# Unread rows' numbers written with the fill of a slot table, three gate buffers, another order of the last batches, and half of one batch's score sums on TensorE

### What does this kernel compute?

```python
xn = layernorm(x)
# branch s: attention among the 16 heads of one position, head size 8, once for each of 4096 positions
q = xn @ Wq + bq ; k, v = split of (xn @ Wdown + bdown) @ Wup + bup     # 16 heads x 8
att = softmax(einsum('bthd,btgd->bthg', rope(q), rope(k)) / sqrt(8))
s = einsum('bthg,btgd->bthd', att, v) @ Wout + bout
# branch g: causal attention over the 8 batches at a position, then a mixture of experts
h1 = xn + causal_attention(layernorm(xn) * w + b) @ proj
probs = softmax(layernorm(h1) @ router) ; two of 8 experts a token, capacity 1280 slots an expert
fc2 = gelu(slots @ w1[e]) @ w2[e]                   # 1280 x 128 -> 1280 x 256 -> 1280 x 128
g = h1 + sum of the two experts' rows, each times its gate
return x + s * silu(g)
```

### What was edited?

1. *Fill.* POOL writes the piece that is filled in (now `empty`, ten quarters for each half of the experts): zeros, and in place 1 the number of an unread row, from `dump`. It does so at the start of its program, behind the loads of the constants. SP fills with 20 DMAs, and a second choice's `told` is reduced by the number that its slot already holds. `read_slots` loses its three instructions for empty slots. The experts are taken in the order 0, 4, 1, 5, 2, 6, 3, 7.
2. *Buffers.* Gates and numbers have three buffers. `read_slots(e)` waits for what expert e-3 left; the wait for the landing of e-2's scatters stands ahead of e's scatters.
3. *Batch 1.* PE sums the first half of the score products only, into bank 0; DVE reduces the second half itself.
4. *End.* ACT does `exponentials(6)` and `exponentials(7)` directly behind the experts. DVE does `differences(7)` before `totals(6)`, and `normalize(6)` after `values(7, 1)`. PE does `sum_values(6, 0)` before the tail sums of batches 0 to 3, and `sum_values(6, 1)` after them. Batches 6 and 7 have their tail sums on DVE (`row_sum`). `gates(7)` stands between ACT's two last copies.

```diff
-PE_SCORES, SCORE_BANK = 1, (0, 7)
+PE_SCORES, SCORE_BANK = 1, 0
+ORDER = [i // 2 + i % 2 * (E // 2) for i in range(E)]
+FIRST_EMPTY = 3
-EXPONENTIAL_AFTER = {0: 3, 2: 4, 7: 6}
+EXPONENTIAL_AFTER = {0: 3, 2: 4}
-TAIL_BANKS = 4
-LAST_TURNED, LAST_OUT = (6, 0), (1, 2)
+TAIL_BANKS, PE_ROWS = 4, 6
+LAST_TURNED, LAST_OUT = (6, 0), (2, 3)
...
-            sp.wait_ge(W["zero_done"], 1)
-            for k in range(CT):
-                sp.dma_start(slots_d[k * E * P:(k + 1) * E * P, :].rearrange("(p a) d -> p a d", p=P),
-                             zeros.broadcast_to([P, E, ROW])).then_inc(W["zero_out"], 16)
+            sp.wait_ge(W["empty_made"], 1)
+            for par in range(2):
+                for a in range(CT):
+                    sp.dma_start(slots_d[0:SLOTS, :].rearrange("(r e a p) d -> p r a e d", r=2, a=CT, p=P)[:, par, a],
+                                 empty[:, par, a:a + 1, :].broadcast_to([P, E // 2, ROW])).then_inc(W["zero_out"], 16)
...
+            less = mrow("dev2", 0, TT).rearrange("p (a s) -> p a s", s=S)
+            of_end = tmp1[:].rearrange("p (a s) -> p a s", s=S)
+            step(V.scalar_tensor_tensor(less, of_end, 2.0 * CAP, token_row(dump[:, 1], 0, TT), ALU.mult, ALU.subtract))
+            step(V.scalar_tensor_tensor(less, of_end, float(E // 2), less, ALU.is_le, ALU.add))
...
-            for k in range(TOPK):
-                i = V.tensor_scalar(told[k], token_row(dump[:, k], 0, TT), float(1 - SLOTS), None, ALU.add)
+            V.tensor_scalar(told[0], token_row(dump[:, 0], 0, TT), float(1 - SLOTS), None, ALU.add)
...
+            V.scalar_tensor_tensor(told[1], token_row(slot[:, 1], 0, TT), -2.0, less, ALU.mult, ALU.subtract)
...
+            def row_sum(s):
+
+                dve.wait_ge(moe_in[s], 16)
+                n = 2 * (s - PE_ROWS)
+                V.tensor_tensor(yg[:, s, :, 0, :], yg[:, s, :, 0, :], yg[:, s, :, 1, :], ALU.add).then_inc(W["row_sum"], 1)
+                dve.wait_ge(W["row_sum"], n + 1)
+                V.tensor_tensor(yg[:, s, :, 0, :], yg[:, s, :, 0, :], xn_all[:, :, s, :], ALU.add).then_inc(W["row_sum"], 1)
...
-                differences(s)
+                if s < S - 1:
+                    differences(s)
                 if s + 1 < S:
                     pairs(s + 1, 0)
                     pairs(s + 1, 1)
                 if s - 1 in PE_PV and s < S - 1:
                     normalize(s - 1)
+                if s == S - 2:
+                    differences(s + 1)
                 totals(s)
                 values(s, 0)
                 if s == S - 1:
-                    normalize(s - 1)
                     normalize_last(0)
+                    row_sum(s - 1)
                 values(s, 1)
                 if s == S - 1:
+                    normalize(s - 1)
                     normalize_last(1)
+                    row_sum(s)
...
-                pe.wait_ge(W["ao_done"], s + 1)
+                pe.wait_ge(W["ao_done"], s + 1 if s < S - 2 else S)
...
-            sum_scores(0)
-            sum_scores(1)
+            sum_scores()
...
+            sum_values(6, 0)
             for s in range(TAIL_BANKS):
                 tail_sum(s)
-            for s in range(TAIL_BANKS, 6):
+            sum_values(6, 1)
+            for s in range(TAIL_BANKS, PE_ROWS):
                 tail_start(s)
                 tail_sum(s)
-            sum_values(6, 0)
-            sum_values(6, 1)
-            for s in range(6, S):
-                tail_start(s)
-                tail_sum(s)
-
-            pe.wait_ge(W["silu_done"], 7)
+            pe.wait_ge(W["silu_done"], 5)
...
+            exponentials(6)
+            exponentials(7)
             keep_attention(5)
-            for s in range(6):
-                gates(s)
-            exponentials(7)
-            for s in range(6, S):
+            for s in range(S - 1):
                 gates(s)
             keep_attention(6)
-            for p in range(2):
-                keep_attention_last(p)
+            keep_attention_last(0)
+            gates(S - 1)
+            keep_attention_last(1)
...
+            Q.memset(empty, 0.0).then_inc(W["empty_clear"], 1)
+            pool.wait_ge(W["consts_in"], n_consts)
+            pool.wait_ge(W["empty_clear"], 1)
+            Q.tensor_scalar(empty[:, :, :, 1], C["dump"][:].rearrange("p (k n) -> p k n", k=TOPK)[:, :, 0:CT], float(FIRST_EMPTY), None, ALU.add).then_inc(W["empty_made"], 1)
...
-                wait_past(pool, "part_kept", PARTS * (e - 1))
-                wait_past(pool, ye_out[par], 16 * CT * (e // 2))
...
+                if e >= 3:
+                    pool.wait_ge(W["part_kept"], PARTS * (e - 2))
+                    pool.wait_ge(ye_out[(e - 3) % 2], 16 * CT * ((e - 3) // 2 + 1))
...
-                Q.tensor_scalar(none_e[:, par], to_e[:, par], 0.0, None, ALU.is_equal).then_inc(W["to_known"], 1)
...
+                pool.wait_ge(W["to_known"], e + 1)
+                wait_past(pool, ye_out[e % 2], 16 * CT * (e // 2))
                 for a in range(CT):
```

More of the change, by code:

```diff
@@ L271, in qk_product @@
             at = slice(a * D, (a + 1) * D)
-            if s == PE_SCORES:
+            if s == PE_SCORES and a < 2:
                 return eng.tensor_tensor(dst.rearrange("p (d h g) -> p d h g", h=H, g=H),
@@ L356, in _ @@
             V = nc.vector
-            V.memset(zeros, 0.0).then_inc(W["zero_done"], 1)
             V.memset(eps[:, 0:1], EPS)
@@ L1255, in gates @@
             def gates(s):
-                act.wait_ge(W["tail_sum"], s + 1)
                 act.wait_ge(W["v_ready"], s + 1)
-                A.activation(v_all[:, s, :], bank[s % TAIL_BANKS], ACT.Silu).then_inc(W["silu_done"], 1)
+                if s < PE_ROWS:
+                    act.wait_ge(W["tail_sum"], s + 1)
+                    A.activation(v_all[:, s, :], bank[s % TAIL_BANKS], ACT.Silu).then_inc(W["silu_done"], 1)
+                else:
+                    act.wait_ge(W["row_sum"], 2 * (s - PE_ROWS) + 2)
+                    A.activation(v_all[:, s, :].rearrange("p (a d) -> p a d", a=TT), yg[:, s, :, 0, :], ACT.Silu).then_inc(W["silu_done"], 1)
             keep_k(1)
@@ L1314, in score_products @@
                 m.then_inc(W["pool_made"], 1)
[L1316 removed]
+            pool.wait_ge(W["zero_out"], 16 * 2 * CT)
             pool.wait_ge(W["index_done"], 1)
```

73 lines of the change are left out of this document (31 added, 42 removed).

### What did one profiled run look like?

One profiled execution on the slowest core, in us unless ns is written; L12 is line 12 of the kernel. 1 busy time (PEld: TensorE's weight loads), 2 busy tenths in 40 slices (PEclk: granted clock), 3 DMA queues, 4 the chain that ended last, 5 costly groups with the idle time before them and its releaser, 6 DMA issues.

```text
span 463.2 us, 4715 instructions
## 1 busy us (share of the span) xinstructions
PE 337.6 (73%) x1518; PEld 247.7 (53%) x1518; DVE 382.1 (82%) x505; ACT 172.8 (37%) x382; POOL 254.4 (55%) x282
## 2 busy tenths in 40 slices
PE   1678986847834758864839997966999569739992
PEld 1565664635723623762626975745777356514852
DVE  5999599967979993799974986999997999780694
ACT  3475365262437100100104308626548544502311
POOL 0579446400005776877737757566977667537502
PEclk9955899786977659895869998988999797979997
DMA  8899910000000111011149112311234111149301
GB/s 206 151 193 200 316 49 2 0 0 2 0 0 29 53 52 52 2 52 52 52 124 257 51 35 59 114 60 53 80 110 121 57 40 47 40 140 297 91 0 45
DMA packets 53558, 38.06 MB, mean 82 GB/s; under 512 B 5337, under 2 KB 50206, under 8 KB 53534
## 3 DMA queue, kind: packets, MB, share of 16 engines
q1 hardware_dynamic: 48926, 28.25, 24.9%
q0 software_dynamic: 4608, 9.51, 6.1%
HBM read 16.55 MB, written 21.20 MB: 82 GB/s over the span
## 4 chain that ended last, share of the span: by engine, by line
PE 35%; DVE 18%; issue 17%; ACT 7%; another core or an unknown queue 3%; DMA 1%; SPq 0%; DVEq 0%; ACTq 0%
PE banks L944 10%; PE banks L916 5%; PE banks L923 4%; PE banks L931 4%; DVE prod L276 4%; PE banks L969 3%; DVE score L615 3%; PE banks L777 2%; ACT flat L1226 2%; DVE prod L285 1%; ACT flat L1240 1%; PE banks L955 1%; PE banks L957 1%; DVE stat L377 1%
## 5 line engine op out<-in xcount | busy, mean ns | idle before, releaser
L1326 POOL DMA_INDIRECT slot_rows<-rows_all,scatter_at x64 | 62.2, 972 | 75.9 <-DVE scatter_at L590 56.9
L1358 POOL DMA_INDIRECT expert_rows<-flat,to_at x80 | 79.1, 989 | 33.0 <-issue 21.5
L944 PE MATMUL banks<-prod,c_identf 128*128 128x256 f32 x256 | 62.8, 405 | 9.5 <-issue 9.2
L1301 POOL TENSOR_TENSOR prod<-rows_all,block_kv 128x64 f32<-128x64 f32 (+3 forms) x64 | 48.7, 796 | 36.9 <-ACT block_kv L1086 36.8
L944 PEld LDWEIGHTS banks<-prod,c_identf 128*128 128x128 f32 x256 | 52.4, 206 | 20.3 <-issue 12.1
L916 PE MATMUL banks<-flat 128*128 128x512 f32 (+1 forms) x96 | 41.0, 576 | 8.3 <-ACT flat L1226 6.4
L276 DVE TENSOR_TENSOR prod<-banks,qkv_h 128x2048 f32<-128x2048 f32 x20 | 44.8, 2282 | 0.6 <-DVE score L615 0.5
L615 DVE TENSOR_REDUCE score<-prod 128x512 f32<-128x4096 f32 x10 | 44.2, 4420 | 0.3
L285 DVE TENSOR_TENSOR prod<-score,banks 128x2048 f32<-128x2048 f32 x16 | 35.6, 2281 | 10.7 <-PE banks L931 10.5
L802 PE MATMUL banks<-wx,qkv_h 128*128 128x128 f32 x192 | 32.0, 328 | 11.9 <-ACT qkv_h L1105 6.7
L276 POOL TENSOR_TENSOR qkv_h<-block_kv,qkv_h 128x2048 f32<-128x2048 f32 x8 | 35.9, 4507 | 6.8 <-ACT block_kv L1110 6.7
(11 more groups left out here) (190 smaller groups left out, 586.0 us busy)
## 6 DMA issues: line engine op xcount, KB each, us to landing
slot_rows<-prod SPq DMA_DIRECT2D x10, 528.0 KB, 12.6
flat<-slot_rows SPq DMA_DIRECT2D x16, 264.0 KB
expert_rows<-prod SPq DMA_DIRECT2D x8, 512.0 KB, 6.9
flat<-expert_rows SPq DMA_DIRECT2D x8, 512.0 KB, 7.4
xn_all<-in_x SPq DMA_DIRECT2D x4, 512.0 KB, 4.9
flat<-in_w SPq DMA_DIRECT2D x16, 128.0 KB
out<-rows_all SPq DMA_DIRECT2D x7, 256.0 KB, 2.3
expert_rows<-flat,to_at POOLq DMA_INDIRECT x80
```

Source lines behind the costliest of these rows:

```text
L944: i = M.matmul(head_bank(s)[:, 2 * p * D:2 * (p + 1) * D].rearrange("p (a h d) -> p a h d", a=2, h=H), C["identf"][:], value_pair(s, p).re ...
L1301: Q.tensor_tensor(from_key(0, par, t).rearrange("p l (m d) -> p l m d", d=HD), q[:, :, t * QH:], block_key(h, par, t).unsqueeze(2).broadca ...
L1326: Q.indirect_dma_start(slots_d, bass.IndirectOffsetOnAxis(ap=scatter_at[:, k, n:n + 1], axis=0), z2x[:, h, s, part], None, element_offset= ...
L1358: Q.indirect_dma_start(expert_d, bass.IndirectOffsetOnAxis(ap=to_at[:, e % 2, a:a + 1], axis=0), ye[:, e % 2, a, :], None).then_inc(ye_out ...
```

### What were the times without the change?

| what | value |
|---|---|
| runs shown, median (lowest to highest) | 464.91 us (464.27 to 466.33) |
| profiled execution, its own time | 464.99 us |
| span of that execution, first to last instruction | 463.2 us |
| mean granted clock of TensorE, share of full speed | 0.849 |
| busy: PE, DVE, ACT, POOL | 337.6, 382.1, 172.8, 254.4 us |

### Did it help?

New time over old: 0.962, so faster.

The changed kernel took **449.27 us** (median of 4 runs, 444.39 to 453.66) beside 465.62 for the kernel before on the same chip (4 runs, 464.27 to 472.04): a ratio of 0.962, 95% interval 0.952 to 0.973, so faster by 2.7 to 4.9%. The forecast was 443.2, range 438.5 to 452. The profiled execution took 448.37 for a span of 446.6; the forecast had been made for a span of 441.4.

A forecast was written before the change was run, and what follows sets the result against it. No engine bounds throughout; the chain of waits is mixed, PE holding 35%. Start of totals(6) at 393.1 plus PE's 34.5 gives 427.6; plus 13.8 a span of 441.4; plus 1.8 around it 443.2 us, range 438.5 to 452.

The forecast's parts named there:

- D: Tail: the moment DVE starts totals(6), forecast at 393.1 us, with exponentials(6) done by then.
- the forecast's own case: Whole kernel: the main forecast holds, with a time of 440.5 to 446.5 us; chance 0.52.
- gain in the tail alone: Rival, whole kernel: PE's slow stretch and ACT's late releases swallow the gains ahead of the tail; 451.5 us, chance 0.25.
- five signs of being wrong: DVE waiting over 2 us at totals(6), PE idle for the gather, 2 us row sums, sum_values(1, 1) ending at 249, longer ACT stops.
- Fill: Front: Pool's memset has 2 us of cover and the 20 DMAs cost nothing; 0.2 us taken for small steps.
- Batch 1: Front: DVE gains one reduction, but values(0, 1) waits for nothing and starts at 182.3 instead of 188.12, 5.8 us less.
- I take 5: Front: expert 0 starts 5 us sooner, within bounds of 0 and 6.5 us.
- PE's slow stretch: Front, sum_values(1, 1) at 229 to 241 us, unexplained: PE enters it with perhaps 15 records left instead of 27.
- Slots and buffers: Experts: Pool saves 2.5 to 3 us per expert where it alone bounds; 2.9 us taken from its pauses.
- the slower rival: Experts: ACT's stops last until Pool pauses, early scatters costing 5.1 us per expert; 468.7 us with five; chance 0.04.
- Tail: End: PE needs 34.5 us from totals(6), DVE 33.1, a margin of 1.4; attention_out(6) at 427.6 instead of 449.37.
- Port: Tail: each DVE row sum beside Pool's gate pairs can pay up to 1.27 us more; as rival 444.3 us, chance 0.10.

The follow-up runs named there:

- 1: The changed kernel run again with nothing edited: median 453.8 us (6 runs), the kernel before on that chip 464.94.
- 2: The changed kernel, with GpSimd holding every scatter run until ScalarE has kept all ten tiles: median 455.42 us, ratio 0.977.
- 4: The changed kernel with both halves of batch 1's score products summed by TensorE again: median 454.6 us, ratio 0.984.
- 8: The kernel before with only marked empty slots and three buffers for gates and numbers: median 468.13 us beside 468.43, ratio 1.000.
- 9: The kernel before with only half of batch 1's score products summed by VectorE: median 458.97 us beside 468.43, ratio 0.986.
- 10: The changed kernel with exponentials(6) done within expert 7, ahead of its gates: median 449.6 us, ratio 0.968.
- 3: The changed kernel with two buffers for gates and numbers, landing wait ahead of the reading: median 450.77 us, ratio 0.965.
- 5: The kernel before with only exponentials(6) and (7) ahead of keep_attention(5) and differences(7) ahead of totals(6), PE's order unchanged: median 467.95 us beside 468.83, ratio 0.996.
- 6: The kernel before with the whole new tail (order of last batches, row sums on VectorE) and nothing else: median 455.7 us, ratio 0.979.
- 7: The changed kernel with the old tail, all else as changed: median 464.4 us beside 468.43 for the kernel before, ratio 0.987.
- 11: The changed kernel with exponentials(6) within expert 7, keep_attention(5) ahead of exponentials(7), and two buffers for gates and numbers: median 454.33 us, ratio 0.976.
- 12: The kernel before with marked empty slots but still two buffers for gates and numbers: median 469.09 us beside 468.78, ratio 1.011.

### Why was the forecast right, and where its steps were not?

The direction held, and so did the place of most of the gain, the tail: 12.35 of the profile's 16.6 us. The median lies in the range, but 16.4 us were gained where 21.7 had been forecast, and luck had a part in it. The forecast's sum was 5.2 us of span too low (441.4 against 446.6), though the profile had 5.3 us at the front that no step of it claimed; without these the sum is 10.5 us off, 9.5 of it ahead of D. The measured 449.27 also lies outside the forecast's own case, 440.5 to 446.5. It lies in the band of the rival "gain in the tail alone", 446.5 to 451.5, and what that rival says happened in this profile: counted from `index_done`, D didn't come sooner. Three of the five signs of being wrong appeared: DVE waited for ACT's exponential at `totals(6)` (3.95 us), the row sums took over 2 us, and ACT had a stop longer than 5 us (7.30, though before had one of 5.66).

*Fill: right.* DVE's reads of unit 1 started at 28.71 (29.23 before). The 5.3 us ahead of `index_done` are not shown to be the fill's. Over the 14 profiles `index_done` lies at 135.4 to 137.6 in seven (after, 1, 2, 4, 8, 9, 10) and at 140.2 to 142.7 in the other seven (before, 3, 5, 6, 7, 11, 12). Experiment 9, with the old fill, is in the early group; 3 and 7, with the new one, in the late. Experiment 7 has the changed kernel's front instruction for instruction, came out at 142.2, and had PEclk 0.50 from 40 to 50 us, like the kernel before. What the two groups differ in is TensorE's granted clock: from 45 to 50 us it was 0.93 to 1.00 in the seven early profiles and 0.50 to 0.65 in the seven late ones, without an exception. So these microseconds go with the granted clock, and not with an edit. Whether that is drawn with each execution or with each program the runs don't say.

*Batch 1: size right at expert 0, mechanism half wrong.* The step that failed is "`values(0, 1)` waits for nothing and starts at 182.3 [...]: 5.8 us less for DVE". The 16 records were done in time, yet DVE waited 6.04 us. The timeline of the changed kernel:

```profile
161.79 9.94 PE L952 MATMUL banks<-prod,c_identf 128*128 128x512 f32 x16 [4.77 <-DVE prod L278]
...
182.67 0.37 ACT L1127 COPY block_kv<-banks 128x256 f32<-128x256 f32 x1 [24.33 <-remote]
182.68 3.91 PE L965 MATMUL banks<-prod,c_identf 128*128 128x256 f32 x17 [0.19 <-issue]
182.90 4.49 DVE L290 TENSOR_TENSOR prod<-score,banks 128x2048 f32<-128x2048 f32 x2 [6.04 <-remote]
...
183.19 8.97 POOL L281 TENSOR_TENSOR qkv_h<-block_kv,qkv_h 128x2048 f32<-128x2048 f32 x2 [4.92 <-ACT block_kv L1127]
```

ACT's copy, for which GpSimd waits here, PE, DVE and GpSimd go on within 0.6 us of each other, 4.4 us after GpSimd's last scatter of the run had ended (178.27). In all 14 profiles `values(0, 1)` starts 46.2 to 46.9 us after `index_done`, with part 3 and without: what ends the wait is not the scores. What holds the engines, the profile calls "remote"; it stays open. The second step, "I take 5" between 0 and 6.5 for expert 0, held: with part 3 expert 0 came 100.1 to 107.3 us after `index_done` (mean 102.7 of 8 profiles), without it 106.6 to 111.3 (mean 108.9 of 6), 6.2 us less. The reason given, more work done before PE's slow stretch, held in five of the eight (after, 2, 7, 9, 10): the late records of the earlier trace rows were in time, and expert 0 came 100.1 to 101.3 us after `index_done`. In the other three (1, 3, 11) the slow stretch was there again, with expert 0 at 103.9 to 107.3. But the forecast carried these 5 us to D, and that step isn't borne out. In the five profiles with the early expert 0 the experts up to the last gate took 153.6 to 157.6 us, in the three others 146.9 to 151.4, so that the last gate came 256.5 us after `index_done` in the mean of the five and 254.4 in that of the three.

*Slots and buffers: the step that failed most.* "Per expert Pool loses three instructions [...] and the landing wait", 2.5 to 3 us where Pool bounds. Both went, and in their place GpSimd waits for ACT's gates: 2.75 to 3.2 us ahead of four of the seven later runs, and 8.65 ahead of the eighth. The profile page's costliest group (idle time before the instructions, and what ended most of it):

```profile
L1381 POOL DMA_INDIRECT expert_rows<-flat,to_at x80 | 79.4, 992 | 46.8 <-ACT flat L1257 24.5
```

The same group of before had 33.0 us of idle time, most of it put down to issue. From one run's start to the next it was mostly 16.3 us, where the kernel before had 15.5 to 16.7: less work for GpSimd didn't shorten the period, and the term that I took as 2.9 us is 0. Experiments 8 and 12 measure the part alone: medians 0.3 us below and 0.3 us above the kernel before. What I had described as the slower rival, with a chance of 0.04, did occur, in one expert, not in five. In the changed kernel:

```profile
369.72 1.00 POOL L1381 DMA_INDIRECT expert_rows<-flat,to_at  x1 [0.54 <-issue]
...
376.01 1.66 ACT L1257 ACTIVATE flat<-banks,gate_e 128x128 f32<-128x128 f32 x6 [7.30 <-remote]
...
377.43 0.97 POOL L1381 DMA_INDIRECT expert_rows<-flat,to_at  x1 [2.46 <-ACT flat L1257]
```

Four scatters (369.72 to 374.97), and ACT stands over them for 7.30 us and resumes a microsecond after they end. The same shape is in 4 and 8, and these three are the profiles with 70 us in the table above, 5 us over the old slots, near the rival's 5.1 per occurrence. With two buffers it didn't occur in three profiles, and holding the run took away the long stop, but neither made the kernel measurably faster.

*D.* "D = 393.1", with "`exponentials(6)` is done by then": DVE was ready at 393.30, but expert 7 ended at 394.85, so that ACT's table load and exponential put D at 397.25. Counted from `index_done`, D didn't come sooner (259.7 before, 260.7 after). The wait seems to have cost nothing: in experiment 10 it was gone, and counted from the last gate `attention_out(6)` came no sooner. PE was the later of the two, as the forecast had it.

*Tail: right.* From D 35.5 us on PE, where I had 34.5; the first start on PE came 4.4 after D (3.8) and the four starts took 4.26 (3.6), the rest by the sum. Experiment 6 gives 11.2 us for the part alone, 6 against 5 gives 12.5, 7 against the changed kernel 13.3 between the same marks. That PE's order decides, and not DVE's wait of 17.85, is what experiment 5 shows.

*Port: the kind right, the size and a place missed.* The forecast took 1.4 us for a row sum, and nothing for the port. Measured beside GpSimd's gates, `row_sum(6)` took 1.13 + 1.65 = 2.78, and `row_sum(7)` 3.39: 1.4 and 2.0 over. With a wait of 0.55 us for the gather and 0.5 more for a `normalize`, DVE was done 35.3 us after D (forecast 33.1) and PE 35.5 (34.5): DVE's margin of 1.4 was all but gone. The same is plain in batch 1:

```profile
187.90 0.68 DVE L633 TENSOR_REDUCE hmax<-score 128x32 f32<-128x512 f32 x1
188.61 0.69 DVE L636 TENSOR_TENSOR score<-banks,hmax 128x512 f32<-128x512 f32 x1
189.22 3.49 DVE L636 TENSOR_TENSOR score<-score,hmax 128x512 f32<-128x512 f32 x1
```

These are three instructions of one size beside GpSimd's second product of 4.5 us, which ends at 192.16. With one input from SBUF, or with one from PSUM and one from SBUF, they take 0.68; with two from SBUF 3.49, that is up to 192.71. Experiment 3 has the same instruction behind the product:

```profile
185.06 8.94 POOL L281 TENSOR_TENSOR qkv_h<-block_kv,qkv_h 128x2048 f32<-128x2048 f32 x2 [0.64 <-issue]
...
195.24 0.68 DVE L636 TENSOR_TENSOR score<-score,hmax 128x512 f32<-128x512 f32 x1
```

There the products had ended at 194.00, and it took 0.68. In the other seven profiles with part 3 it took 2.76 to 3.49 and ended about 0.55 us after the product. The Trainium skill, "SBUF — State Buffer", section "SBUF: two separate sides", states this as a rule: a VectorE instruction with two SBUF inputs and a GpSimd one that reads SBUF lock the pair of ports in turn for a whole instruction. The rows agree. The forecast had not seen that part 3 makes such an instruction out of one that read PSUM: up to 2.8 us of DVE that stand in no term of the sum.

**By the times**, the tail alone gives 0.979 and batch 1 alone 0.986; their product, 0.965, is near what the whole change gives, 0.962, and parts 1 and 2 give 1.000. With an interval of about 0.01 to either side of each, this agrees with the split but doesn't prove it. The profile of experiment 9 is less kind than its times: of its 6.5 us of span 6.4 are ahead of `index_done`. How much of batch 1's gain reaches the end is open: from `index_done` to the end of the span it makes 0.1, 3.4 and 7.3 us in the three pairs that differ by it alone (before and 9, 4 and after, 8 and 7). From `index_done` to D the eight profiles with part 3 took 258.9 us in the mean and the six without it 263.6, so some of it does seem to arrive, though these kernels differ in other parts too.

**What stays open**: what sets the granted clock at the front; and what "remote" is. The stops that were looked at end one to four and a half microseconds after a run of scatters, or after its first four. That GpSimd's issuing causes ACT's and PE's stops was not tried by itself. No version that beats the changed kernel was found.

### What carries over to other kernels?

The longest wait in a profile names who is late, not what to move: before taking it away, write down what the waiting engine needs next and from whom, and move that as well (17.85 us removed alone gave nothing measurable, with PE's order 11 to 13). An engine that issues less gains only if its run starts, not its pauses, set the period: compare the distance between run starts with the chain of the others, and if they are equal, the freed time turns into a wait and, as three profiles here suggest, may let it start something early that disturbs. When a median scatters by 1%, cut the profile at a few marks and compare distances between neighbours: that separated a batch's 6 us from a clock's 5.

### What did the runs show of the hardware that was not expected?

*The end.* The granted clock of TensorE falls to the lower level behind `attention_out(6)` in every profile, and how long the end takes goes with how soon it falls. In ten profiles it fell 4.2 us or more after that mark, and the span ended 13.8 us after it. In experiments 2 and 10 it fell after 2.9 and 2.2 us, and the end took 14.3 and 14.8; in 11 and 6 after 0.7 and 0.4 us, and it took 15.7 and 15.8. The last two had PE waiting 1.07 us for DVE ahead of the mark. Experiment 2 had the same wait, 1.03 us, and paid a quarter of it, and experiment 10 paid 1.1 us without such a wait, so the wait alone isn't the cause. What the lower level costs is seen in experiment 11: the bias and the projection behind the transposes took 2.07 and 2.08 us, in the changed kernel 1.12 and 1.16. The windows of experiment 11:

```profile
432.00:437.00 5.00, 4.74 (x13) 1.99 (x11) 4.96 (x2) 1.71 (x3) 3.04 (x3) 1.00 0.18 52
437.00:443.00 6.00, 4.51 (x14) 2.77 (x15) 3.42 (x5) 0.58 (x1) 2.14 (x2) 0.63 0.30 87
```

Its `attention_out(6)` starts at 437.82, 0.7 us ahead of the fall. In the changed kernel that mark is at 432.77, 4.4 us ahead of it:

```profile
432.00:437.00 5.00, 3.85 (x20) 2.22 (x19) 4.19 (x4) 2.23 (x5) 3.60 (x3) 1.00 0.25 73
437.00:441.00 4.00, 2.87 (x10) 2.18 (x10) 1.65 (x3) 1.11 (x3) 2.54 (x2) 0.52 0.22 64
```

So the same end, in the eight kernels that have the new one, lies between 13.8 and 15.8 us, by when the clock falls. What makes it fall sooner or later the runs don't say.

*The front.* Kernels that are the same up to 142 us reach `index_done` at 136.5 or 142.2. In every profile of the first kind TensorE had 0.93 to 1.00 of its full clock from 45 to 50 us, and in every one of the second kind 0.50 to 0.65.
